# Flamingo block on one core: the first four causal steps in parts inside the last cross steps

**Trace summary.** The page is one execution under the profiler, slowest core; times in us unless marked ns, Lnnn a source line. Parts: engine busy times, 40 slices in busy tenths (PEclk is TensorE's granted clock), DMA queues, the critical chain, the costliest instruction groups (busy, mean ns, idle before and its releaser), DMA issues.

```text
span 429.4 us, 9273 instructions
## 1 busy us (share of the span) xinstructions
PE 374.4 (87%) x3206; PEld 168.6 (39%) x3206; DVE 342.9 (80%) x881; ACT 271.3 (63%) x620; POOL 167.2 (39%) x298
## 2 busy tenths in 40 slices
PE   4546879999999999999999969997999999999863
PEld 2222323333343333333333334344455456545431
DVE  5468768999998899998999924167999999999941
ACT  2321148888888888888888727654556565656532
POOL 1774134243432343243400010113565666566533
PEclk9999999999999999999999969899999999999986
DMA  4498786978755667655444002202233234233300
GB/s 125 126 185 186 126 201 151 208 149 158 183 144 123 137 157 173 141 128 126 124 115 83 3 2 56 56 2 56 65 103 97 69 100 106 69 81 105 90 26 24
DMA packets 61173, 46.82 MB, mean 109 GB/s; under 512 B 19174, under 2 KB 56504, under 8 KB 61128
## 3 DMA queue, kind: packets, MB, share of 16 engines
q1 hardware_dynamic: 59876, 45.65, 45.8%
q10 hardware_dynamic: 1252, 0.59, 0.5%
HBM read 27.84 MB, written 17.92 MB: 107 GB/s over the span
## 4 chain that ended last, share of the span: by engine, by line
PE 54%; ACT 12%; issue 9%; DVE 8%; DMA 6%; POOL 5%; SPq 4%; ACTq 0%; POOLq 0%; DVEq 0%
PE psum L660 10%; PE psum L617 8%; PE psum L760 8%; ACT probs L925 4%; PE psum L792 4%; PE psum L772 4%; DMA pairs<-qk_levels 3%; DVE neg_max L1108 3%; PE psum L796 3%; POOL qk_f L511 3%; PE psum L818 3%; POOL qk_rest L517 2%; PE psum L811 2%; ACT qk_raw L862 2%; PE psum L677 2%
## 5 line engine op out<-in xcount | busy, mean ns | idle before, releaser
L1108 DVE TENSOR_REDUCE neg_max<-psum 128x2 f32<-128x512 f32 x256 | 168.1, 684 | 22.8 <-PE psum L617 21.4
L925 ACT ACTIVATE probs<-psum 128x512 f32<-128x512 f32 x256 | 148.0, 598 | 36.9 <-PE psum L645 33.9
L617 PE MATMUL psum<-stacks 54*128 54x256 bf16 x512 | 101.1, 292 | 7.5 <-DVE neg_max L1108 3.0
L645 PE MATMUL psum<-stacks 56*128 56x256 bf16 x512 | 99.1, 279 | 0.2
L660 PE MATMUL psum<-probs,v_cols 128*32 128x256 f32 x1024 | 82.7, 396 | 5.0 <-ACT pv_out L862 4.8
L617 PEld LDWEIGHTS psum<-stacks 54*128 54x128 bf16 x512 | 30.3, 97 | 86.5 <-issue 42.3
L1209 DVE TENSOR_REDUCE neg_max_f<-psum 128x4 f32<-128x512 f32 x64 | 43.6, 687 | 9.9 <-PE psum L796 9.9
L542 POOL TENSOR_SCALAR_AFFINE_SELECT probs_f<-probs_f 128x512 f32<-128x512 f32 x64 | 40.7, 649 | 21.2 <-ACT probs_f L978 18.4
L511 POOL TENSOR_TENSOR qk_f<-qk_raw,mask_all 128x512 f32<-128x512 f32 x16 | 20.3, 1270 | 72.2 <-ACT qk_raw L862 72.2
L978 ACT ACTIVATE probs_f<-psum 128x512 f32<-128x512 f32 x64 | 36.2, 595 | 5.1 <-PE psum L811 4.9
L760 PE MATMUL psum<-wfT,xnT 128*128 128x512 f32 x64 | 34.0, 656 | 0.3 <-DVE kv_sel L1269 0.3
(11 more groups left out here) (127 smaller groups left out, 571.6 us busy)
## 6 DMA issues: line engine op xcount, KB each, us to landing
stacks<-pairs SPq DMA_DIRECT2D x32, 384.0 KB
pairs<-qk_levels SPq DMA_DIRECT2D x31, 192.0 KB, 2.2
pairs<-qk_levels SPq DMA_DIRECT2D x31, 128.0 KB, 2.1
qf_levels<-qf_lev SPq DMA_DIRECT2D x32, 96.0 KB, 1.9
qf_stack<-qf_levels SPq DMA_DIRECT2D x16, 192.0 KB, 2.9
xs<-in_x SPq DMA_DIRECT2D x16, 128.0 KB, 4.0
ctx<-in_ctx SPq DMA_DIRECT2D x16, 128.0 KB, 2.2
mask_all<-in_mask_Bx1x_fk SPq DMA_DIRECT2D x16, 128.0 KB, 3.8
```

Source lines behind the costliest of these rows:

```text
L617: last = mm(psum[:, bank_max[b.times(H, h) % len(bank_max)], t * C:(t + 1) * C], stacks[first:first + MAX_X, b.slot(RING), 0, h // 2, t * ...
L645: last = mm(psum[:, bank_exp[h % 2], t * C:(t + 1) * C], stacks[first:first + ROWS_X, b.slot(RING), 1, h // 2, t * P:(t + 1) * P], stacks[ ...
L925: nc.scalar.activation(probs[:, quad % 2, j, :], psum[:, bank_exp[e % 2], :], ACT.Exp)\
L1108: v.tensor_reduce(out=neg_max[:, nxt.slot(), h % 2, h // 2 * PT:(h // 2 + 1) * PT], in_=psum[:, bank_max[nxt.times(H, h) % len(bank_max)], ...
```

**Timings so far.**

| | before |
|---|---|
| time, median of 3 runs | 431.97 us (429.94 to 432.83) |
| time of the profiled execution | 431.16 us |
| its span in the trace | 429.4 us |
| mean granted TensorE clock | 0.974 of full speed |
| TensorE matmul busy | 374.4 us (87%) |
| VectorE busy | 342.9 us (80%) |
| ScalarE busy | 271.3 us (63%) |
| GpSimd busy | 167.2 us (39%) |

**Task.**

```python
x = x + tanh(g_xattn[0]) * xattn(layernorm(x), ctx, mask, mask, Wq, bq, Wk, bk, Wv, bv)
x = x + tanh(g_ffn[0]) * ffn(layernorm(x), W_gate, W_qkv)

def xattn(target, source, ...):          # (16, 128, 256), the channel axis is 128, t = s = 256
    q, k, v = Wq @ target + bq, Wk @ source + bk, Wv @ source + bv     # 16 heads of 8
    dot = mask * (q . k / sqrt(8)) - (1 - mask) * 1e6                  # (b, 16, 256, 256)
    return (softmax(dot) * mask) @ v

def ffn(x, W_gate, W_qkv):               # t = 128, 16 heads of 16
    gating = softmax(x @ W_gate.T)
    indicator, top1 = one_hot(argmax(gating)), max(gating)
    q, k, v = split(x @ W_qkv.T)
    k1 = sum_h indicator * k;  v1 = sum_h indicator * top1 * v         # one key, one value for a token
    att = softmax(causal(q . k1 / sqrt(16)))                           # (b, 16, 128, 128)
    return att @ v1
```

**Modification.** The four causal steps -3 to 0 are no longer blocks. `place(s, h)` gives the causal step and the slot of the cross step, and each engine emits a named part of a causal step at its own slot. VectorE's causal step is a class with four parts (`enter`, `norm`, `maxima`, `values`), which a full step runs one after the other. The first transposes and projections of batch 0 now stand in slots 6 and 9 of cross step 14, between slots that still write scores for the maxima; the transposes of batch 0 go to bank C, since bank B is in use. The causal maxima of batches 0 and 1 use bank 0 for every block of four heads, each after the reduction of the block ahead; from batch 2 on they alternate as they did. In cross step 17, TensorE turns the last cross outputs at slot 1, runs the score blocks of causal step 0 at slot 2, turns the outputs back at slot 7, and does the rest of causal step 0 at slot 8. ScalarE's block is split into functions in the same way (their bodies are the lines that stood in the block, and are left out below). SyncE and GpSimd keep their order.

```diff
-        bank_max_f = [0, BANK_D]
+        def bank_max_f(b, n):
+            return BANK_D if b.c >= 2 and n % 2 else 0
         bank_exp = [2, 3]
...
-        def joins(s, h, place):
-            return s.c - JOIN >= -3 and h == (place if s.c - JOIN > -3 or place < JOIN_HEAD else H - 1)
+        def place(s, h):
+            return s.c - JOIN, h
...
-                    if joins(s, h, JOIN_HEAD):
-                        causal_step(Batch(s.c - JOIN))
+                    at = place(s, h)
+                    if at == (-3, 6):
+                        pe.wait_ge(S["causal_ready"], 1)
+                        f_turn_x(Batch(0))
+                    if at == (-3, 9):
+                        f_project_gq(Batch(0))
+                    if at == (-2, 2):
+                        pe.wait_ge(S["max_taken"], H * B)
+                        f_project_kv(Batch(0))
+                    if at == (-2, 4):
+                        f_turn_x(Batch(1))
+                    if at == (-2, 7):
+                        f_project_gq(Batch(1))
+                    if at == (-2, 9):
+                        f_turn_k(Batch(0))
+                    if at == (-2, 13):
+                        f_project_kv(Batch(1))
+                    if at in ((-1, 1), (-1, 3), (-1, 5), (-1, 7)):
+                        f_max_scores(Batch(0), h // 2)
+                    if at == (-1, 6):
+                        f_turn_x(Batch(2))
+                    if at == (-1, 9):
+                        f_project_gq(Batch(2))
+                    if at == (-1, 10):
+                        f_turn_max(Batch(0))
+                    if at == (-1, 11):
+                        f_turn_k(Batch(1))
+                    if at == (-1, 13):
+                        f_project_kv(Batch(2))
+                    if at == (0, 2):
+                        f_units(Batch(0))
+                    if at == (0, 8):
+                        f_after_units(Batch(0))
+            def bank_turn_x(b):
+                return BANK_C if b.c == 0 else BANK_B
             def f_turn_x(b):
                 pe.wait_ge(S["f_xn"], b.times(1, 1))
+                if b.c == 0:
+                    pe.wait_ge(S["maxT_copied"], B - 1)
                 for c in range(PT):
-                    last = nc.tensor.transpose(psum[:, BANK_B, c * T:(c + 1) * T], xn_f[:, c * P:(c + 1) * P], ident[:, :])
+                    last = nc.tensor.transpose(psum[:, bank_turn_x(b), c * T:(c + 1) * T], xn_f[:, c * P:(c + 1) * P], ident[:, :])
                 last.then_inc(S["f_xnT_mm"], 1)
...
             def f_turn_k(b):
                 pe.wait_ge(S["f_kT_in"], b.times(1, 1))
-                nc.tensor.transpose(psum[0:ROWS, bank_max_f[0], 0:T // 2].bitcast(BF16), kf_rows[:, :],
+                if b.c in (1, 2):
+                    pe.wait_ge(S["f_maxT_copied"], b.c)
+                nc.tensor.transpose(psum[0:ROWS, bank_max_f(b, 0), 0:T // 2].bitcast(BF16), kf_rows[:, :],
                                     ident_bf[:, :]).then_inc(S["f_kT_mm"], 1)
             def f_max_scores(b, n):
                 if n == 0:
                     pe.wait_ge(S["f_kT"], b.times(1, 1))
                     pe.wait_ge(f_stack_in[b.slot()], b.uses(len(Q_RUNS) * DMA, len(Q_RUNS) * DMA))
-                if n == 1:
+                if n == (0 if b.c < 2 else 1):
                     reached(pe, S["f_maxT_copied"], b, 1)
-                    if b.c < 2:
-                        pe.wait_ge(S["x_updated"], B - 1 + b.c)
-                reached(pe, S["f_max_taken"], b, 4, n - 1)
-                bank = bank_max_f[n % 2]
+                    if b.c == 2:
+                        pe.wait_ge(S["x_updated"], B)
+                reached(pe, S["f_max_taken"], b, 4, n if b.c < 2 else n - 1)
+                bank = bank_max_f(b, n)
...
-            def causal_step(s):
-                before, nxt, nxt2, new = s + -1, s + 1, s + 2, s + 3
-                if s.c == -3:
-                    pe.wait_ge(S["causal_ready"], 1)
-                    pe.wait_ge(S["max_taken"], H * B)
+            def f_units(s):
+                before, nxt, new = s + -1, s + 1, s + 3
                 for n in range(4):
                     if live(s):
                         f_exp_scores(s, n)
...
                         f_max_scores(nxt, n)
                     if n == 2 and live(new):
                         f_turn_x(new)
+            def f_after_units(s):
+                before, nxt, nxt2, new = s + -1, s + 1, s + 2, s + 3
                 if live(new):
                     f_project_gq(new)
...
-                    if joins(s, h, JOIN_HEAD):
-                        causal_step(Batch(s.c - JOIN))
+                    at = place(s, h)
+                    if at == (-3, 7):
+                        f_copy_x(Batch(0))
+                    if at == (-3, 10):
+                        f_copy_q(Batch(0))
+                        f_high_q(Batch(0))
+                    if at == (-3, 13):
+                        f_mid_q(Batch(0))
+                    if at == (-2, 2):
+                        f_weigh_heads(Batch(0))
+                    if at == (-2, 5):
+                        f_copy_x(Batch(1))
+                    if at == (-2, 8):
+                        f_copy_q(Batch(1))
+                        f_high_q(Batch(1))
+                    if at == (-2, 10):
+                        f_copy_k(Batch(0))
+                    if at == (-2, 12):
+                        f_mid_q(Batch(1))
+                    if at == (-1, 2):
+                        f_weigh_heads(Batch(1))
+                    if at == (-1, 7):
+                        f_copy_x(Batch(2))
+                    if at == (-1, 10):
+                        f_copy_q(Batch(2))
+                        f_high_q(Batch(2))
+                        f_copy_max(Batch(0))
+                    if at == (-1, 12):
+                        f_copy_k(Batch(1))
+                        f_mid_q(Batch(2))
+                    if at == (0, 2):
+                        causal_step(Batch(0))
...
-                    if joins(s, h, 12):
-                        causal_step(Batch(s.c - JOIN))
+                    at = place(s, h)
+                    if at == (-3, 3):
+                        ramp[-3].enter()
+                    if at == (-3, 5):
+                        ramp[-3].norm()
+                    if at == (-2, 1):
+                        ramp[-2].enter()
+                    if at == (-2, 2):
+                        ramp[-2].norm()
+                    if at == (-2, 4):
+                        ramp[-2].maxima()
+                    if at == (-2, 6):
+                        ramp[-2].values()
+                    if at == (-1, 0):
+                        ramp[-1].enter()
+                    if at == (-1, 2):
+                        ramp[-1].norm()
+                    if at == (-1, 6):
+                        ramp[-1].maxima()
+                    if at == (-1, 10):
+                        ramp[-1].values()
+                    if at == (0, 0):
+                        ramp[0].enter()
+                    if at == (0, 4):
+                        ramp[0].norm()
+                    if at == (0, 6):
+                        ramp[0].maxima()
+                    if at == (0, 10):
+                        ramp[0].values()
...
+            class Causal:
...
+                def enter(self):
+                    nxt2 = self.nxt2
+                    if nxt2.c == -1:
+                        dve.wait_ge(S["causal_ready"], 1)
+                    stat = self.moments_part(0)
+                    if live(nxt2):
+                        dve.wait_ge(S["f_q_copied"], nxt2.times(1, 1))
+                        v.tensor_reduce(out=top_neg[:, 0:1], in_=logit[:, :], op=ALU.max, axis=AX.X, negate=True)\
+                            .then_inc(S["f_logit"], 1)
+                    stat = self.moments_part(1, stat)
+                    if live(nxt2):
+                        dve.wait_ge(S["f_logit"], nxt2.times(1, 1))
+                    head = self.choose_part(0)
+                    self.moments_part(2, stat)
+                    self.head = self.choose_part(1, head)
+                def norm(self):
+                    new = self.new
+                    self.reduce_max(0)
+                    self.head = self.choose_part(2, self.head)
                     if live(new):
...
+                        dve.wait_ge(S["f_rstd"], new.times(1, 1))
+                        normalise(new, xn_f, meanvar_f, rstd_f, S["f_xn"])
+                def maxima(self):
+                    nxt, nxt2 = self.nxt, self.nxt2
+                    self.reduce_max(1)
+                    self.head = self.choose_part(3, self.head)
+                    self.reduce_max(2)
+                    self.reduce_max(3)
+                    if live(nxt):
+                        dve.wait_ge(S["f_max_taken"], nxt.times(4, 4))
+                    split = self.split_part(0)
                     if live(nxt2):
...
```

(129 more changed lines are left out.)

34 lines of the change are left out of this document (8 added, 26 removed).

**Outcome.** Change in run time: -1.6%.

After: 423.88 us, median of 4 runs (423.52 to 424.58). Before, on the same chip: 430.96 us, median of 4 (429.71 to 432.83). The ratio is 0.9842, with a 95% interval of 0.9815 to 0.987: 1.6% faster, or 6.8 us (7.1 us by the medians). A second set of runs, with before beside it again, gave 424.76 us against 430.10 us, a ratio of 0.9873 (0.9833 to 0.9914).

The account below looks back on a forecast made before the run. Bound: VectorE's maxima until about 248 us, TensorE's work, clock and stops from 250 to 293 us, then both at the causal rate. Gains 7.4, costs 2.5, shorter waits 1: about 5.9 us, giving 426.1 us, range 421.5 to 431.0.

Parts of the forecast that it names:

- the last joint: Turning of the last cross outputs, where TensorE waits 0.81 and 1.20 us: score blocks between them fill the second, 1.2 us.
- Full clock: Behind the 2.81 us stop the clock drops to 0.66; TensorE kept working should have full clock, giving back 3.4 us.
- The stop of 2.81 us: TensorE's stand before the first causal transposes: should go, for about 1.3 us of VectorE work in cross step 14.
- The 1.20 us ahead of the last turn back: TensorE's second wait around the turning of the last cross outputs: filled by score blocks, 1.2 us gained.
- 1.2 us for the one bank: Batch 1's score blocks and reductions alternate on one bank: may cost some 0.4 us a block over three blocks.
- The spreading of causal steps -2 and -1: Fewer short waits for projections and key choice, spread through steps 15 and 16: returns perhaps 1 us.
- The strongest way to the other side: Misplaced parts in fixed order stall TensorE, the low clock returns or stays longer: 436 us; slower by over 1% had 0.09.
- the first joint: TensorE's 2.81 us stand before the first causal transposes: the stop should go and full clock give back 3.4 us.

**Why the prediction was right.**

The forecast was 426.1 us, 5.9 us faster; measured were 423.88 us, 6.8 us faster by the ratio. The direction and the main mechanism were right, and several terms were mis-sized. In the profiled executions the clock gave 1.3 us more than forecast and the last joint 0.5 us more, while moving the work gave 0.6 us less and the spreading 0.3 us less, so the errors partly cancelled, which is luck.

**The main cause of the gain is TensorE's clock.** In the profiled execution of before, TensorE ran much of 250 to 275 us at 1.2 GHz, which cost about 5.1 us; in after its clock was full from there to 400 us. That the stop ahead causes it is shown: with 13 dummy matmuls in that stop and nothing else changed, the clock was 1.00, the first key and value projection took 1.88 us in place of 3.56, and the stretch of both traces that holds the change, from cross step 13 to causal step 2, fell from 82.08 to 77.40 us, 4.7 of the change's 6.8 us. By its times the dummy work alone was worth a ratio of 0.9923, about half of the whole gain. Its five executions had mean clocks of 0.978 to 0.983, and 17 of 18 executions of the kernel before had 0.970 to 0.975. The remaining one points the same way: its mean clock was 0.981 and it took 427.04 us where the median is 430.51. The Trainium skill, page "TensorE: Matmul & The Clock Gate", Part 1, says that "the default state is throttled, and activity releases the throttle". The trace agrees in so far as useless matmuls were enough to keep the clock at 1.00 here.

**Full clock, forecast at 3.4 us: right in kind, too small.** The forecast read one window of 10 us at a mean of 0.66, and the filled stop was worth 4.7 us. A second low stretch near 267 to 271 us was not counted. It was gone too once the first stop was filled. Why it went isn't settled: TensorE's pauses there were about as long in both kernels.

**The stop of 2.81 us, forecast to be gone for 1.3 us of cost: too optimistic.** In the old order, the projection of keys and values started 4.4 us behind the last maxima, even at full clock (in the kernel with dummy matmuls in the stop: maxima done at 247.7 us, projection at 252.1 us). With the entry of batch 0 alone moved into cross step 14, the rest left in blocks (427.05 us), it started at once. But cross step 14, the last with maxima, paid: from the first reciprocal of cross step 13 to the end of the last maxima the time went from 20.2 us (227.89 to 248.08) to 23.4 us (227.59 to 250.97) in after. VectorE's busy time in it grew by 1.5 us (19.85 to 21.33), close to the 1.3 us forecast, but TensorE stood for 1.17, 0.32 and 0.19 us in it and took on 2.2 us of work (0.41 + 0.62 + 1.14), for which the forecast had no term. Moving the work was worth 0.94 us beyond filling the stop with nothing useful, where the forecast had 2.81 - 1.3 = 1.5 us.

**The 1.20 us ahead of the last turn back, and 1.2 us for the one bank: sizes about right, what they can set off missed.** The forecast had the score blocks of causal step 0 fill the wait ahead of the last turn back, and the one PSUM bank for the maxima of batch 1 cost as much. The first causal score block now follows the start of the last turn by 0.47 us in place of 2.10, and the blocks with what stands between them take 5.08 us (285.08 to 290.16) in place of 3.91. The forecast let the two cancel, and they nearly do: against the kernel with the entry of batch 0 alone moved, whose clock was full here too, after is 0.55 us shorter from the turn of the last outputs to causal step 2 (18.23 in place of 18.78). What the forecast left out is what follows where the wait isn't filled. With causal step 0 put back as one block behind the last turns, and two banks, the kernel took 426.07 us, 1.3 to 2.2 us over after, and the clock fell to 0.66 over the 5 us around and behind the stops of 0.81 and 1.20 us. With the block and one bank it took 430.33 us, as slow as before, and in its profile TensorE stayed at 1.2 GHz past 300 us. With dummy matmuls in those stops the profiled execution kept its clock, and the time was 427.79 us. At full clock the block with one bank took 1.45 us more in this stage than the block with two (20.23 against 18.78), near the 1.2 us forecast. So in these runs the one bank was affordable where no stop that brought the clock down lay ahead of it.

**The spreading of causal steps -2 and -1, forecast to return 1 us: about 0.7 us.** Step -2 returned 1.13 us: from the end of the last cross maxima to the turn of the outputs of batch 14 the kernel with the entry of batch 0 alone moved took 18.88 us (251.52 to 270.40) and after 17.75 us (250.97 to 268.72), at full clock in both, and a wait of TensorE of 0.85 us for ScalarE's copy is gone. Step -1 cost 0.46 us: from that turn to the turn of batch 15 it took 15.43 us before (275.77 to 291.20) and 15.89 us after (268.72 to 284.61). A wait of 1.13 us of the key transpose for ScalarE's copy of the maxima is new there; both use the one bank.

**The strongest way to the other side, parts that stall each other until the clock falls,** didn't come about in after. The kernel with causal step 0 as one block and one bank is that case in small, at 430.33 us where the forecast had 436 us for it.

**What to carry to other kernels.**

Count a long standstill of TensorE twice, once for itself and once for the low clock that may follow it; at the first joint here the second was worth 4.7 us, and the first, net of what moving the work cost, 0.9 us. Test it cheaply: put matmuls whose result nobody reads into the stop and look at the granted clock. Take a chain that alternates two engines for a risk where TensorE has stops ahead of it: behind two unfilled stops such a chain cost 4.4 us of stretch here, and with the stops filled the same chain ran at full clock in its profile.

**What the runs showed of the hardware.**

Stops far shorter than 2.8 us went along with a fall: pauses of 0.81 and 1.20 us with 0.63 us of matmuls between them were followed by 0.50 in the two kernels with causal step 0 put back as a block (a pause of 1.13 us lay some 4 us ahead of them), while in before, in the kernel with the first stop filled and in the one with the entry of batch 0 alone moved the same two pauses were followed by 1.00. In the 5 us ahead of the first pause TensorE was busy for 3.87 us in the former two and for 4.75 us in the latter three; whether that decides it was not tested. In after it was busy for 3.87 us too, with the pause of 0.81 us alone behind it, and the clock stayed at 1.00. The way back to the full clock took unequal times too. In the kernel with two banks TensorE worked without a wait from 286.2 us on, and the clock was full from 290 us on; in the kernel with one bank it worked without a wait from 291.4 us on, and the clock was still 0.50 at 300 us.

In the first 66 us of a kernel the clock that the profile shows isn't borne out by the matmuls. Windows and timeline of before:

```profile
59.69 0.42 PE L617 MATMUL psum<-stacks 54*128 54x256 bf16 x1
...
68.45 0.27 PE L617 MATMUL psum<-stacks 54*128 54x256 bf16 x1
```

```profile
60.00:65.00 5.00, 4.62 (x37) 1.40 (x37) 3.66 (x9) 3.12 (x7) 0.71 (x2) 1.00 0.73 149
```

The row says 1.00, but the same matmul takes 0.42 us there and 0.27 us from about 67 us on, and in after it is the same. A low clock that the row doesn't show would explain it. It lies in both kernels alike and ahead of the change.

The end of the kernel is loose by 1.4 us for the same instructions. Windows of after in the first set and then in the second:

```profile
400.00:410.00 10.00, 6.28 (x38) 3.19 (x38) 6.04 (x17) 4.13 (x8) 4.00 (x6) 0.83 0.16 45
```

```profile
400.00:410.00 10.00, 7.54 (x38) 3.93 (x38) 5.24 (x14) 3.37 (x7) 3.88 (x6) 0.66 0.10 25
```

From the start of causal step 2 to the end of the span the first took 421.9 - 302.84 = 119.1 us and the second 422.5 - 302.05 = 120.5 us, with a lower clock as the pipeline drained. The kernels with the entry of batch 0 alone moved (120.4 us) and with causal step 0 put back and two banks (120.3 us) had the long end as well, before (119.4 us) and before with its stop filled (119.2 us) the short one. What decides it is open.
